# A blocked scan with softmax weights: one copy of the score columns in place of four, and the batch mask applied after the exponential

### What is the reference?

```python
# B, T, D = 4, 2048, 256; W = 64
def _L0_attn_ref(feature, wq_w, wq_b, w2_w, w2_b, ln_g, ln_b):
    q_local = feature @ wq_w + wq_b
    init_buf = feature[:, :W, :]
    def step(buf, q_i):
        ki = concatenate([buf, zeros((B, 1, D))], axis=1)
        scores = einsum('bwd,d->bw', q_i[:, None, :] * ki, w2_w) + w2_b[0]
        alpha = softmax(scores, axis=1)
        v_i = einsum('bwd,bw->bd', ki, alpha)
        return concatenate([buf[:, 1:, :], v_i[:, None, :]], axis=1), v_i
    _, vs = scan(step, init_buf, qs)                  # 1984 steps, one after another
    v_local = concatenate([feature[:, :W, :], transpose(vs)], axis=1)
    y = tanh(v_local) * feature + feature
    return layer_norm(y, ln_g, ln_b)

x = layernorm(x + attn(x))        # the part with the scan
x = layernorm(x + moe_ffn(x))     # 8 experts, 2 for each token, hidden width 1024
```

### Which lines change?

The scores stand in PSUM once, 33 columns (32 scores and the column of the sum). ScalarE's exponential writes 128x32 into a new tile `Enar`. VectorE reads `Enar` four times by a broadcast and multiplies it by `inside`, a 128x128 matrix of zeros and ones, into `Ein`. `inside` is made once, from `mask_in`. The -1e15 is no longer added. The `a` sums and their constant part stream 33 columns in place of 132; in the preparation of the next block five products become two, which cover scores and coefficients together in 97 columns. ScalarE's copy of the widened constant part falls away.

```diff
@@ TensorE @@
-            def every(a):
-                return a.unsqueeze(1).to_broadcast([P, B, G1])
             def weigh_a(k, weights, rows_, start=False, stop=True):
-                a_sum = mm(ps_na[k % 2][:, 0:AB].rearrange("p (b i) -> p b i", b=B), weights, every(rows_[:, W:GX + 1]),
-                           start=start, stop=stop)
+                a_sum = mm(ps_na[k % 2][:, 0:G1], weights, rows_[:, W:GX + 1], start=start, stop=stop)
             def const_a(k, part):
-                mm(ps_na[k % 2][:, 0:AB], ident, part[:, AG:AG + AB], stop=False)
+                mm(ps_na[k % 2][:, 0:G1], ident, part[:, W:GX + 1], stop=False)
-            def prep_zero(nb):
+            def prep_const(nb, slot):
                 pe.wait_ge(zrow_ready, nb)
+                pe.wait_ge(r0_ready, nb)
                 pe.wait_ge(e0_ready, nb)
                 hold(pe, "pe", zexp_ready, nb)
-                a = ps_a[:, AG:AG + AB].rearrange("p (b i) -> p b i", b=B)
-                every_zero = zrow[W:AUG, W:GX + 1].unsqueeze(1).to_broadcast([B, B, G1])
-                mm(a, zexp[W:AUG, :], every_zero, stop=False)
-                mm(a[:, :, 0:S], ident, const("mask_in").rearrange("p (b i) -> p b i", b=B), start=False, stop=False)
-            def prep_const_a(nb, slot):
-                pe.wait_ge(r0_ready, nb)
-                a = ps_a[:, AG:AG + AB].rearrange("p (b i) -> p b i", b=B)
-                mm(a, Eold[0][:], every(R[slot][:, W:GX + 1]), start=False)
-                mm(ps_a[:, AB:ALEN], zexp[W:AUG, :], zrow[W:AUG, :], stop=False)
-            def prep_const_b(slot):
-                mm(ps_a[:, AB:ALEN], Eold[0][:], R[slot][:], start=False).then_inc(const_psum, 1)
+                mm(ps_const, zexp[W:AUG, :], zrow[W:AUG, :], stop=False)
+                mm(ps_const, Eold[0][:], R[slot][:], start=False).then_inc(const_psum, 1)
@@ sweeps @@
-                    if k == 3 and prep:
-                        prep_zero(n)
                     if k == 4:
-                        if prep:
-                            prep_const_a(n, 1 - p)
                         if row(n, 4):
                             logits(n - 4)
+                        if prep:
+                            prep_const(n, 1 - p)
                     if k == 5:
-                        if prep:
-                            prep_const_b(1 - p)
@@ ScalarE @@
             def weights(k):
-                act.activation(Ein[k % 2][:].rearrange("p (b i) -> p b i", b=B),
-                               ps_na[k % 2][:, 0:AB].rearrange("p (b i) -> p b i", b=B)[:, :, 0:S], ACT.Exp, scale=rz
-                               ).then_inc(e_done, 1)
+                act.activation(Enar[:], ps_na[k % 2][:, 0:S], ACT.Exp, scale=rz).then_inc(n_done, 1)
...
-                        act.copy(Asb[:, AG:AG + AB], ps_na0[:, 0:AB]).then_inc(a_kept, 1)
@@ VectorE @@
+            v.tensor_scalar(inside[:], const("mask_in"), 0.0, None, ALU.is_ge).then_inc(mask_made, 1)
...
+            def weights(k, t):
+                v.wait_ge(n_done, t)
+                v.tensor_tensor(Ein[k % 2][:].rearrange("p (b i) -> p b i", b=B),
+                                Enar[:].unsqueeze(1).to_broadcast([P, B, S]),
+                                inside[:].rearrange("p (b i) -> p b i", b=B), ALU.mult).then_inc(e_done, 1)
...
                     scale_rows(k, X[k % 2] if k < FULL else R[p]).then_inc(x_done, 1)
+                    if k < FULL:
+                        weights(k, te + k + 1)
                     if k == 0:
-                        v.tensor_copy(Asb[:, AB:ALEN], ps_nb0[:, 0:GX + 1]).then_inc(b_kept, 1)
+                        v.tensor_copy(Asb[:], ps_nb0[:, 0:GX + 1]).then_inc(b_kept, 1)
```

More of the change, by code:

```diff
@@ L28 @@
 G1 = S + 1
-AG, AB = 0, B * G1
-ALEN = AB + GX + 1
 FIXED = 6
@@ L88, in build @@
         ps_flag = ps_na1[0:1, 200:201]
-        ps_const = ps_a[:, 0:ALEN]
+        ps_const = ps_a[:, 0:GX + 1]
         ps_old = ps_a[:, 256:256 + P]
@@ L147, in build @@
         zexp = sb("zexp", [AUG, P])
-        Apart = sb("Apart", [P, ALEN])
-        Asb = sb("Asb", [P, ALEN])
+        Apart = sb("Apart", [P, GX + 1])
+        Asb = sb("Asb", [P, GX + 1])
+        Enar = sb("Enar", [P, S])
         Eold = [sb(f"Eold{i}", [P, P]) for i in range(2)]
@@ L152, in build @@
         Ein = [sb(f"Ein{i}", [P, P]) for i in range(2)]
+        inside = hot[2]
         Dn = sb("Dn", [P, S])
@@ L206, in build @@
         pre_pe, pre_dve = sem("pre_pe"), sem("pre_dve")
-        ld_aug = sem("ld_aug")
+        ld_aug, mask_made = sem("ld_aug"), sem("mask_made")
         sblk_ready, win_scored, win_max, win_maxb, shift_ready, step_ready = (
@@ L215, in build @@
                              "old1n_psum", "e1_ready", "r1_ready"))
-        a_psum, b_psum, recip_done, x_done, x_again, e_done, a_kept, b_kept = (
-            sem(s) for s in ("a_psum", "b_psum", "recip_done", "x_done", "x_again", "e_done", "a_kept", "b_kept"))
+        a_psum, b_psum, recip_done, x_done, x_again, n_done, e_done, b_kept = (
+            sem(s) for s in ("a_psum", "b_psum", "recip_done", "x_done", "x_again", "n_done", "e_done", "b_kept"))
         dif_ready, dmax_got, dmax_ready, flag_psum, flag_ready = (
@@ L606, in const_a @@
             def const_a(k, part):
-                mm(ps_na[k % 2][:, 0:AB], ident, part[:, AG:AG + AB], stop=False)
+                mm(ps_na[k % 2][:, 0:G1], ident, part[:, W:GX + 1], stop=False)
             def const_b(k, part):
-                mm(ps_nb[k % 2][:, 0:GX + 1], ident, part[:, AB:ALEN], stop=False)
+                mm(ps_nb[k % 2][:, 0:GX + 1], ident, part[:], stop=False)
             def prep_window(nb, q):
@@ L700, in sweeps @@
                     if k == 1:
-                        pe.wait_ge(a_kept, nb)
                         pe.wait_ge(b_kept, nb)
@@ L751, in scan_block @@
                     if prep:
-                        mm(ps_na0[:, 0:AB], ident, Asb[:, AG:AG + AB], start=False)
-                        mm(ps_nb0[:, 0:GX + 1], ident, Asb[:, AB:ALEN], start=False)
+                        mm(ps_na0[:, 0:G1], ident, Asb[:, W:GX + 1], start=False)
+                        mm(ps_nb0[:, 0:GX + 1], ident, Asb[:], start=False)
                     const_a(1, Asb)
@@ L787, in _ @@
             prep_old0(1, 0, 0)
-            prep_zero(1)
-            prep_const_a(1, 0)
-            prep_const_b(0)
+            prep_const(1, 0)
             old1_scores(1, 0, 1)
@@ L1103, in _ @@
             v.wait_ge(ld_const, 16)
+            v.tensor_scalar(inside[:], const("mask_in"), 0.0, None, ALU.is_ge).then_inc(mask_made, 1)
+            v.wait_ge(mask_made, 1)
             v.tensor_copy(R[0][:, 0:W], const("coef01")[:, 0:W])
@@ L1214, in scan_block @@
                     scale_rows(5, R[p]).then_inc(x_again, 1)
+                    weights(5, v.snap(extra) + (n - 1) * FULL + 1)
                     v.wait_ge(a_psum, v.snap(extra) + (n - 1) * FULL + 2)
@@ L1218, in scan_block @@
                     scale_rows(6, X[0]).then_inc(x_done, 1)
+                    weights(6, v.snap(extra) + (n - 1) * FULL + 2)
                     v.wait_ge(b_psum, t1 + 2)
```

### What does the profiler show before the change?

How to read it: one execution, slowest core, us unless ns; L and a number is a source line. 1 busy time by engine, 2 the same in 40 slices (tenths; PEclk the granted TensorE clock), 3 DMA queues, 4 the chain that set the end, 5 groups by cost and what they waited for, 6 DMA issues and landing times.

```text
span 2160.4 us, 39750 instructions
## 1 busy us (share of the span) xinstructions
PE 1724.0 (80%) x11923; PEld 1446.8 (67%) x11923; DVE 1060.5 (49%) x3154; ACT 637.6 (30%) x1565; POOL 728.1 (34%) x1170
## 2 busy tenths in 40 slices
PE   5688889899898989899567999999999999991000
PEld 4576777777777777777345788788878788881000
DVE  2144444444444444444496554555454555444665
ACT  2422223222223222323201334344334443440000
POOL 1122334333333333333304231313131322106876
PEclk9888888888888888989688999999999999995555
DMA  5500000000000000000000121212122121105444
GB/s 129 145 13 10 0 10 10 10 10 10 10 10 10 10 10 10 10 0 10 20 0 29 41 82 54 79 40 82 47 79 77 51 79 50 49 20 174 127 127 125
DMA packets 81656, 100.40 MB, mean 46 GB/s; under 512 B 16985, under 2 KB 71074, under 8 KB 81442
## 3 DMA queue, kind: packets, MB, share of 16 engines
q1 hardware_dynamic: 69282, 65.75, 9.8%
q0 software_dynamic: 12288, 33.57, 5.4%
HBM read 65.74 MB, written 33.56 MB: 46 GB/s over the span
## 4 chain that ended last, share of the span: by engine, by line
PE 73%; issue 11%; POOL 7%; DVE 5%; ACT 2%; DMA 1%; ACTq 0%; POOLq 0%; SPq 0%; DVEq 0%
PE bank L505 71%; POOL wbuf L483 5%; DVE h_low L1374 1%; ACT h_high L1050 1%; PE bank L574 1%; PE bank L676 1%; DVE w_low L1362 1%; PE bank L847 1%; ACT arena L909 1%; POOL rstd_out L496 0%; DVE dT_high L1352 0%; DVE dT_low L1355 0%; DMA bqcol<-in_L_attn_wq_b 0%; DVE dT L1285 0%; POOL w_both L451 0%
## 5 line engine op out<-in xcount | busy, mean ns | idle before, releaser
L505 PE MATMUL bank<-w_both,h_high 128*128 128x512 f32 x1024 | 370.2, 403 | 28.9 <-DVE h_low L1374 16.8
L1055 ACT ACTIVATE arena<-bank,b1T 128x512 f32<-128x512 f32 x256 | 176.5, 689 | 547.3 <-PE bank L505 547.1
L1374 DVE TENSOR_TENSOR h_low<-arena,h_high 128x512 fp32r<-128x512 f32 x256 | 202.9, 805 | 231.3 <-ACT h_high L1050 231.2
L458 POOL DMA_INDIRECT stage<-x_rows,slot_token x128 | 138.0, 1078 | 517.0 <-PE bank L847 387.4
L505 PE MATMUL bank<-w_both,h_low 128*128 128x256 f32 x1024 | 289.4, 283 | 0.0
L961 ACT ACTIVATE Ein<-bank,col 128x128 f32<-128x128 f32 x322 | 118.2, 367 | 486.3 <-DVE col L1135 473.8
L505 PEld LDWEIGHTS bank<-w_both,h_high 128*128 128x128 f32 x1024 | 194.8, 190 | 79.0 <-DVE h_low L1374 22.1
L505 PE MATMUL bank<-X,Ein 128*128 128x132 f32 (+1 forms) x1140 | 222.0, 318 | 2.2 <-DVE X L1139 2.0
L505 PE MATMUL bank<-dT_high,w_high 128*128 128x512 f32 x512 | 200.4, 391 | 5.4 <-POOL w_both L451 3.5
L505 PE MATMUL bank<-dT_high,w_low 128*128 128x512 f32 x512 | 200.5, 392 | 0.0
L505 PE MATMUL bank<-dT_low,w_high 128*128 128x512 f32 x512 | 200.0, 391 | 0.0
(11 more groups left out here) (174 smaller groups left out, 2818.1 us busy)
## 6 DMA issues: line engine op xcount, KB each, us to landing
wbuf<-in_L_ffn_w SPq DMA_DIRECT2D x16, 1024.0 KB, 8.0
expert_out<-orow SPq DMA_DIRECT2D x32, 512.0 KB, 2.9
stage<-in_L_attn_feature SPq DMA_DIRECT2D x64, 128.0 KB, 2.5
x_rows<-xs SPq DMA_DIRECT2D x16, 512.0 KB
out<-stage SPq DMA_DIRECT2D x64, 128.0 KB, 2.6
xs<-x_rows SPq DMA_DIRECT2D x8, 512.0 KB, 9.4
stage<-x_rows,slot_token POOLq DMA_INDIRECT x128, 2.9
wbuf<-expert_out,slot_get POOLq DMA_INDIRECT x128, 2.9
```

The costliest lines, as they stand in the source:

```text
L458: pool.indirect_dma_start(stage[j % 2][:, t, :], None, x1d, bass.IndirectOffsetOnAxis(ap=slot_token[:, n:n + 1], axis=0), bounds_check=NT ...
L505: return pe.matmul(o, l, r, start=start, stop=stop, **kw)
L1055: act.activation(h_raw[:, m, :], ps_h[m % len(ps_h)][:], ACT.Relu, bias=b1T[:, bass.ds(e, 1), m:m + 1].rearrange("p o m -> p (o m)")).then ...
L1374: v.tensor_tensor(h_low[:, m, :], h_raw[:, m, :], h_high[:, m, :].bitcast(F32), ALU.subtract).then_inc(h_ready, 1)
```

### How long did it take before?

| | |
|---|---|
| time, median of 3 runs | 2156.61 us (2155.76 to 2158.57) |
| the profiled execution's own time | 2162.24 us |
| its span | 2160.4 us |
| TensorE matmuls, busy | 1724.0 us, 80% |
| TensorE weight loads, busy (they overlap the matmuls) | 1446.8 us, 67% |
| VectorE / ScalarE / GpSimd, busy | 1060.5 us, 49% / 637.6 us, 30% / 728.1 us, 34% |
| chain that ended last | PE 73%, issue 11%, POOL 7%, DVE 5%, ACT 2% |
| scan, 300 to 900 us: PE busy; mean granted clock | 542.7 of 600 us; 0.89, 0.86, 0.86, 0.89 in its four quarters |

### What did the forecast say?

TensorE's own matmuls were taken to bound the scan; at 1.2 GHz, 4.9 plus about 0.6 us less the saving gave some 4.6 us a block, 285 us in all, about 2440 us. Predicted 2430 us, range 2105 to 2480.

### Did it help?

The kernel now needs 12.8% more time.

| | before | after |
|---|---|---|
| time, median of four launches | 2156.19 us (2153.69 to 2158.57) | 2432.56 us (2430.75 to 2436.41) |
| ratio, 95% interval | | 1.1284 [1.1265, 1.1304] |
| span of the profiled execution | 2160.4 us | 2429.9 us |
| scan, 300 to 900 us: mean granted clock | 0.87 | 0.50 |
| the same 600 us: matmul records of TensorE | 4790 | 3496 |

The scan alone became 269.1 us longer, and so did the span (269.5 us). What lies before and behind the scan takes the same time as it did, within 2 us. The ratios in this document leave out one launch of the kernel before with the multiplication added, which took 2243.90 us at a mean clock of 0.77 over the whole kernel, where the other five had 0.89.

The account below looks back on a forecast made before the run.

Parts of the forecast that it names:

- Narrower operands save little: TensorE matmuls in the scan: each costs its 128-wide weight load, about 0.11 us, whatever it streams.
- The structure alone: Per scan block: six matmuls fewer, one loop step more; 0.5 to 0.9 us saved at the clock of before, 30 to 55 us.
- Matmuls that prepare the next block cover the added multiplication in most sweeps, not in the fourth: Scan loop: preparation matmuls hide VectorE's added 0.25 us and hand-over, except in the fourth sweep, which loses its filling.
- The clock costs 5.5 us a block: Scan with TensorE staying at 1.2 GHz: wide matmuls cost 4.9 us more per block, small ones about 0.6 us.
- the saving: Per scan block, 0.5 to 0.9 us gained at the clock of before, subtracted from the cost of the slow clock.
- the first term: The slow clock's cost per scan block, 5.5 us: 4.9 us for wide matmuls and about 0.6 us for small ones.
- The strongest way to the other side: In the scan, the clock rises as before because weight loads keep TensorE as busy: 2115 us; chance of faster 0.38.

### Why was the prediction right: the streams got narrower, no matmul got shorter, and TensorE stayed at 1.2 GHz?

**The main cause.** The kernel went from 2156.19 to 2432.56 us because TensorE's granted clock, 0.87 of 2.4 GHz on average in the scan before, was 0.50 in all of the scan after. With the change in place, only the four copies of the 33 score columns were streamed again, columns that nobody reads; the number of matmuls, their weights and all waits stayed. That took the clock back to 0.86 and the time to 2121.33 us, 311 us less. With three copies the time was 2218.37 us at a clock of 0.71. At one and the same clock the width has no effect on the time: whole blocks at half clock took 18.5 or 18.9 us with three copies as with one. So what the kernel streams sets its clock here, and the clock sets the time. Streamed copies are also written to PSUM, and no run tells reading them from writing them.

**Narrower operands save little: right.** The prediction said that each of these f32 matmul records costs the load of its 128 weight columns, about 0.11 us at the full clock, whatever it streams. Where the first sweeps stream wide and the later ones narrow, in the same block at the full clock, four records of 132 and 97 columns and four of 33 and 97 both take 0.52 us. At half clock it is 0.87 against 0.86 us. The Trainium skill, page "TensorE: Matmul & The Clock Gate", section "LDWEIGHTS (loading the stationary operand)", puts a load at its number of columns divided by 1.2, in ns, which makes an estimate of 107 ns for 128 columns: the records of 8 columns, 0.12 us apart at the full clock, come close to it. At the half clock the same records lie 0.21 us apart, and there the measurement decides.

**The structure alone wins 30 to 55 us at the clock of before: right in sum, too high at the full clock.** The change has six matmul records per block less and one step on VectorE more, for which the prediction forecast 0.5 to 0.9 us saved a block. With the clock of before restored by the four copies, the kernel took 2121.33 us against 2157.95 us for the kernel before beside it: 36.6 us less, 0.6 us a block, ratio 0.9843 [0.9826, 0.9861]. But a block that ran at the full clock throughout took 12.55 us against 12.80 us, so it saved only 0.25 us; the rest was saved in blocks with a part at half clock.

**Matmuls that prepare the next block cover the added multiplication in most sweeps, not in the fourth: nearly.** With the four copies, TensorE waited for the new product 54 times in 44 blocks, about a quarter of a microsecond each time: once in every block, and a second time in ten of them. The prediction missed a second pause. The matmuls that were moved forward had also filled the time behind the last sweep; without them TensorE waited 0.35 us in every block for the block's last rows, where the kernel before had a gap of 0.13 us. The multiplication took 0.33 us on average in the kernel after (0.25 were forecast, where half of the row used, 0.42 us, is 0.21), and the exponential 0.29 in place of 0.37 us (0.25 forecast). Added by itself to the kernel before, the multiplication made the blocks at the full clock longer (12.96 to 13.57 us, against 12.80 us). Yet that kernel took 2145.19 us, ratio 0.9928 [0.9904, 0.9952], with its clock at 0.91 against 0.87. It is not what made the kernel slow: the kernel with four copies has it too and is faster than before.

**The clock costs 5.5 us a block, with the saving 4.6 us net, 285 us in all: right, the first term a little large.** Between four copies and one lie 311 us in 62 blocks, 5.0 us each, where 4.9 us for the wide matmuls and 0.6 us for the small ones were forecast (47 matmuls at 0.10 us more each are 4.7 us, not 4.9). Less the measured saving of 0.6 us that is 4.4 us net, 274 us in all (311 less 37); the measured difference is 276 us. Part of the overestimate may be that the waits for the product, seen at the full clock, vanish at the half clock, where TensorE comes later anyway; this was not measured apart. That the forecast of 2430 us came within 3 us is luck in part: the sum gave 2440 us and the forecast stands 10 us below it without a reason, and the cost of the clock (5.5 for 5.0 us) and the saving (0.9 for 0.6 us) were both too large and offset each other.

**The strongest way to the other side did not happen, but its price was right.** The prediction held that the clock might rise as before, since weight loads keep the engine just as busy, and gave 2115 us for it. The streams widened again give 2121.33 us. Narrow as they are, the matmuls fill 14.4 of the 14.5 us of sweeps in a block in the profile, and the clock stays down; over 600 us of the scan TensorE was busy for 578.3 us at a clock of 0.50, and for 531.1 us at 0.86 with the four copies. A busy share read from the profile doesn't show whether the clock will rise. The Trainium skill's same page, section "What's actually happening", has the clock gate follow how busy the engine has been recently, with the two levels 1.2 and 2.4 GHz. The two levels are those of the trace; the busy time of the profile's records is not the measure that the gate followed here.

The trace of before held the hint that the prediction used. In the gap between blocks or just behind it (here 1.08 us up to 612.46 us) the clock fell to half, 34 times between 300 and 900 us, and it came back only after wide matmuls had run without a pause. Stretches of the kernel before (length, busy of PE, PEld, DVE, ACT and POOL, clock, DMA share, GB/s):

```profile
606.00:610.00 4.00, 3.87 (x35) 3.28 (x35) 2.25 (x11) 1.32 (x4) 2.38 (x7) 1.00 0.00 0
612.30:617.50 5.20, 5.04 (x29) 4.72 (x30) 1.68 (x7) 1.44 (x5) 3.25 (x6) 0.50 0.00 0
617.50:625.00 7.50, 7.18 (x60) 5.91 (x58) 3.88 (x16) 2.41 (x9) 1.98 (x6) 0.90 0.00 0
```

The change narrowed those very matmuls. What the trace of before could not tell was whether the width or the unbroken work brought the clock back; so the range had to hold both outcomes, and it was wide.

### What carries over to other kernels?

Before narrowing the streams of small matmuls, see whether the stream sets their spacing or the load of the weights does; where four records of 8 columns take 0.47 us and four of 132 and 97 columns 0.42 to 0.53 us, as here, narrowing saves nothing. Then look at the granted clock: a kernel that loses and regains its full clock many times may depend on those "useless" columns to regain it, as here, where streaming the same 33 columns four times, three of them unread, made the kernel 311 us faster. Take the gain of such a change (fewer matmuls) and keep the width, and compare mean clocks before anything else when a change that removes work makes the time longer.

### What did the runs show of the hardware that was not expected?

- Width bore on keeping the clock as well as on regaining it. With four copies in the first sweeps of a block only, and 33 columns in the later ones, the clock came back in each block. In some the later sweeps ran at 1.00 to the end, in spite of a pause of 0.23 us; in others it fell before the block was over, after 0.27 us idle in 3.60 us and ahead of the gap between blocks. Between 300 and 900 us it fell 39 times in 41 blocks, against 24 times in 44 with four copies throughout. So the kernel took 2166.6 us, near the 2157.95 us of before and 45 us above the one with four copies throughout, at a mean clock of 0.78 against 0.86.
- With the multiplication added by itself to the kernel before, the mean clock was 0.91 in place of 0.87, and it fell 23 times in place of 34 in 600 us, with TensorE busy for 534.8 in place of 542.7 us. The kernel became 0.7% faster, though its blocks at the full clock became longer. The reason stays open.
- With three copies the clock averaged 0.61 in one stretch of 150 us and 0.80 in the next, of a program that repeats itself. Once it stayed at half clock for 57.7 us without a break, about three blocks long, and then came back.
- With the same matmuls, a block took 12.55 us where it ran at the full clock throughout (four copies) and 18.5 or 18.9 us at half clock (one copy): about one and a half times as long, not twice. TensorE's pauses, 1.90 us of the block at the full clock, don't double, and some of its groups of records don't either: eight on `init` took 0.42 us at the full clock and 0.65 us at half.
